# Attention scores on eight array tiles, with VectorE copying them out of single banks

**Profile.** How to read it: one execution, slowest core, us unless ns; L and a number is a source line. 1 busy time by engine, 2 the same in 40 slices (tenths; PEclk the granted TensorE clock), 3 DMA queues, 4 the chain that set the end, 5 groups by cost and what they waited for, 6 DMA issues and landing times. The chain is left out here.

```text
span 3659.1 us, 127418 instructions
## 1 busy us (share of the span) xinstructions
PE 3488.3 (95%) x51726; PEld 2482.9 (68%) x51726; DVE 3380.6 (92%) x5653; ACT 2975.8 (81%) x5323; POOL 2576.1 (70%) x3343
## 2 busy tenths in 40 slices
PE   0799999999999999999999999999799999999999
PEld 0588888888888878788888888888444444444444
DVE  9799999999999999999999999999699888888887
ACT  0799999999999989899999999998577777777774
POOL 1677777777777777677777777777555666665654
PEclk9999999999999999999999999999899999999999
DMA  9344444444434433333333333333333433443332
GB/s 396 109 136 124 115 132 133 119 121 133 131 118 123 127 87 101 84 104 104 97 90 104 104 94 94 104 101 83 119 140 145 155 155 146 154 155 144 154 155 84
DMA packets 497157, 464.06 MB, mean 127 GB/s; under 512 B 10176, under 2 KB 469824, under 8 KB 478144
## 3 DMA queue, kind: packets, MB, share of 16 engines
q1 hardware_dynamic: 496576, 455.92, 39.2%
HBM read 321.40 MB, written 134.48 MB: 125 GB/s over the span
## 5 line engine op out<-in xcount | busy, mean ns | idle before, releaser
L1080 POOL TENSOR_TENSOR sb_tf<-sb_cf 128x1024 f32<-128x1024 f32 x256 | 610.1, 2384 | 415.8 <-DVE sb_tl L1061 386.4
L527 PE MATMUL ps_t<-sb_ident,sb_d 128*108 128x128 f32 x4096 | 662.6, 284 | 8.2 <-ACT sb_pt L752 7.1
L574 PEld LDWEIGHTS ps_s<-sb_kf,sb_qb 128*64 128x64 f32 x16384 | 519.2, 138 | 170.4 <-issue 166.2
L703 DVE TENSOR_TENSOR sb_qb<-ps_q,sb_own_head 128x1024 f32<-128x1024 f32 x512 | 621.0, 1213 | 10.5 <-PE ps_q L509 10.4
L835 POOL TENSOR_TENSOR sb_erel<-sb_brel 128x288 f32<-128x288 f32 x512 | 351.2, 686 | 381.4 <-DVE sb_brel L645 379.7
L966 PE MATMUL ps_c<-sb_th,sb_wc_h 128*128 128x512 f16 x1536 | 586.7, 382 | 23.9 <-DVE sb_tl L1061 23.8
L574 PE MATMUL ps_s<-sb_kf,sb_qb 128*64 128x54 f32 x16384 | 585.8, 225 | 1.6 <-DVE sb_scores L676 1.6
L966 PE MATMUL ps_c<-sb_tl,sb_wc_h 128*128 128x512 f16 x1536 | 585.5, 381 | 0.0
L966 PE MATMUL ps_c<-sb_th,sb_wc_l 128*128 128x512 f16 x1536 | 585.3, 381 | 0.0
L865 POOL TENSOR_TENSOR sb_zl<-sb_zf,sb_zh 128x396 f16<-128x396 f32 x512 | 480.8, 939 | 78.1 <-ACT sb_zh L818 78.0
L851 POOL TENSOR_TENSOR sb_prod<-sb_rel,sb_shift 128x192 f32<-128x192 f32 x1024 | 502.5, 512 | 0.0
(11 more groups left out here) (136 smaller groups left out, 8282.4 us busy)
## 6 DMA issues: line engine op xcount, KB each, us to landing
sb_xb<-rows SPq DMA_DIRECT2D x128, 780.0 KB, 7.3
sb_xc<-x SPq DMA_DIRECT2D x64, 1280.0 KB, 5.3
sb_x<-rows SPq DMA_DIRECT2D x128, 512.0 KB, 4.0
x<-sb_x SPq DMA_DIRECT2D x128, 512.0 KB, 3.8
out<-sb_oc SPq DMA_DIRECT2D x64, 1024.0 KB, 3.9
sb_abuf<-rows SPq DMA_DIRECT2D x16, 2048.0 KB, 11.7
sb_st<-rows SPq DMA_DIRECT2D x64, 512.0 KB, 5.1
sb_raw<-wconv SPq DMA_DIRECT2D x1, 576.0 KB, 3.8
```

The lines of the kernel that those rows point to most:

```text
L527: last = pe.transpose(ps_t[0:KV, wj * 128:(wj + 1) * 128], d[:, at:at + KV], ident[:])
L574: last = pe.matmul(s_at, qb[:, qc:qc + QB], kf[:, kc:kc + KR], start=True, stop=True)
L703: dve.tensor_tensor(view(qb, 0, 128, vh * QBW + p * NW * QB, [[QB, NW], [QN, HEADS], [1, QN]]), view(ps_q, 0, 128, 0, [[QN, NW], [0, HEADS ...
L1080: pool.tensor_tensor(tf[:, k * TF:(k + 1) * TF], view(cf, 0, 128, c0 + ra * W, [[2 * W, PAIRROWS], [1, W]]), view(cf, 0, 128, c0 + rb * W, ...
```

**Starting point.**

| what | value |
|---|---|
| time, median of 3 | 3662.57 us |
| span of the profiled execution | 3659.1 us |
| TensorE matmul busy | 3488.3 us (95%) |
| VectorE busy | 3380.6 us (92%) |
| ScalarE busy | 2975.8 us (81%) |
| GpSimd busy | 2576.1 us (70%) |
| score matmuls (line 574) | 16384, 225 ns each as recorded |
| query copies (line 703) | 512, 1213 ns each |

**Computes.**

```python
qkv = jnp.einsum('bchw,oc->bohw', x, W_qkv)          # 4 heads of 32 channels
q, k, v = jnp.split(qkv, 3, axis=1)                  # q: 8x8 windows; k, v: 12x12 windows around them
attn = jnp.einsum('bnd,bmd->bnm', q * SCALE, k)
attn = attn + rel_pos_emb(q, rel_height, rel_width) + FIXED_MASK   # the mask leaves each query the keys of its own parity
attn = jax.nn.softmax(attn, axis=-1)
out = jnp.einsum('bnm,bmd->bnd', attn, v)
x = x + W_out @ out                                   # second layer: a 3x3 convolution, masked by tiles, plus bias
```

**Change tried.** Scores are computed for two heads at a time: two copies of the queries instead of four, each matmul over 64 partitions (two heads' channels) and 32 columns. The parity picks the column strip (32 partitions of the output), the pair of heads picks the row half of the array and one of two banks. A group has 32 matmuls in place of 16. There is one pair of banks for all groups: VectorE copies all 54 columns of the 8 slots to SBUF (three buffers), and everything after works from there; the next group's scores wait for that copy (`s_out`). The tables, the transposes' order and the views of the output matmuls follow the new layout.

```diff
-QB = C // 2
+HT = HEADS // 2
+RT = HT * DH
+QB = HT * QN
...
-            rel = sb("rel", 2 * PAIRS * 2 * RN, F32, pb)
...
-            sp_ = sb("scores", 2 * NS, F32, pb)
+            SC = PAIRS * KR
+            SBUFS = 3
+            sp_ = sb("scores", SBUFS * SC, F32, pb)
...
-            ps_s = [ps("ps_s0"), ps("ps_s1")]
+            ps_s = ps("ps_s", 1024)
...
+            def scores_at(n):
+
+                return view(sp_, 0, 128, n % SBUFS * SC, [[KR, PAIRS], [1, KN]])
...
                             if g == 0:
                                 pe.wait_ge(sem["qb_done"], (u + 1) * PAR)
                                 pe.wait_ge(sem["kf_done"], (u + 1) * PAR)
-                            need(pe, sem["s2_done"], n - 1)
+                            need(pe, sem["s_out"], n)
                             ub = slot % 2
-                            for pr in range(PAIRS):
-                                py, wj = divmod(pr, GW)
-                                for px in range(2):
-                                    p, w = 2 * py + px, GW * g + wj
-                                    s_at = ps_s[g % 2][px * QB:(px + 1) * QB, pr * KR:(pr + 1) * KR]
+                            for wj in range(GW):
+                                w = GW * g + wj
+                                for p in range(PAR):
                                     qc = ub * QBW + (p * NW + w) * QB
                                     kc = ub * KU + (p * NW + w) * KR
-                                    last = pe.matmul(s_at, qb[:, qc:qc + QB], kf[:, kc:kc + KR], start=True, stop=True)
+                                    for r in range(2):
+                                        own = slice(r * RT, (r + 1) * RT)
+                                        s_at = ps_s[p * QB:(p + 1) * QB, r * 512 + wj * KR:r * 512 + (wj + 1) * KR]
+                                        last = pe.matmul(s_at, qb[own, qc:qc + QB], kf[own, kc:kc + KR],
+                                                         start=True, stop=True)
                             last.then_inc(sem["s_mm"], 1)
...
                         if on(n, GT):
                             dve.wait_ge(sem["s_mm"], n + 1)
-                            need(dve, sem["prod_done"], n - 1)
-                            dve.tensor_copy(view(rel, 0, 128, b0 * PAIRS * 2 * RN, [[2 * RN, PAIRS], [1, 2 * RN]]),
-                                            view(ps_s[g % 2], 0, 128, KN, [[KR, PAIRS], [1, 2 * RN]])
-                                            ).then_inc(sem["rel_out"], 1)
+                            need(dve, sem["norm_done"], n - 2)
+                            dve.tensor_copy(view(sp_, 0, 128, n % SBUFS * SC, [[GW * KR, 2], [1, GW * KR]]),
+                                            view(ps_s, 0, 128, 0, [[512, 2], [1, GW * KR]])
+                                            ).then_inc(sem["s_out"], 1)
...
                         if on(n - 1, GT):
                             dve.wait_ge(sem["e_done"], n)
-                            need(dve, sem["norm_done"], n - 2)
-                            dve.tensor_tensor(by_pair(sp_, b1), view(ps_s[1 - g % 2], 0, 128, 0, [[KR, PAIRS], [1, KN]]),
+                            dve.tensor_tensor(scores_at(n - 1), scores_at(n - 1),
                                               view(erel, 0, 128, 0, [[KN, PAIRS], [1, KN]]), ALU.add
                                               ).then_inc(sem["s2_done"], 1)
...
-                            dve.tensor_tensor(view(qb, 0, 128, vh * QBW + p * NW * QB, [[QB, NW], [QN, HEADS], [1, QN]]),
-                                              view(ps_q, 0, 128, 0, [[QN, NW], [0, HEADS], [1, QN]]),
-                                              view(own_head, 0, 128, 0, [[0, NW], [1, HEADS], [0, QN]]), ALU.mult
+                            dve.tensor_tensor(view(qb, 0, 128, vh * QBW + p * NW * QB, [[QB, NW], [QN, HT], [1, QN]]),
+                                              view(ps_q, 0, 128, 0, [[QN, NW], [0, HT], [1, QN]]),
+                                              view(own_head, 0, 128, 0, [[0, NW], [1, HT], [0, QN]]), ALU.mult
                                               ).then_inc(sem["qb_done"], 1)
...
                         if on(n, GT):
-                            pool.wait_ge(sem["rel_out"], n + 1)
+                            pool.wait_ge(sem["s_out"], n + 1)
```

More of the change, by code:

```diff
@@ L94, in conv_preact_program @@
         shift = sb("shift", 2 * QS, F32)
-        own_head = sb("own_head", HEADS, F32)
+        own_head = sb("own_head", HT, F32)
         edge = sb("edge", 2 * STRIPS, F32)
@@ L383, in conv_preact_program @@
         with ExitStack() as pb:
-            names = ("zf_done", "zh_done", "zl_done", "q_mm", "k_mm", "kf_done", "qb_done", "s_mm", "rel_out", "prod_done",
+            names = ("zf_done", "zh_done", "zl_done", "q_mm", "k_mm", "kf_done", "qb_done", "s_mm", "s_out", "prod_done",
                      "b_done", "e_done", "s2_done", "max_done", "sub_done", "exp_done", "sum_done", "rcp_done",
@@ L516, in project, with transposes @@
                     last.then_inc(sem["k_mm"], 1)
-                def transposes(m, par, py):
-                    if py == 0:
+                def transposes(m, par, r):
+                    if r == 0:
                         pe.wait_ge(sem["norm_done"], m + 1)
@@ L525, in transposes @@
                     for wj in range(GW):
-                        at = par * DB + (py * GW + wj) * DSLOT - WK * wj
+                        at = par * DB + (r * GW + wj) * DSLOT - WK * wj
                         last = pe.transpose(ps_t[0:KV, wj * 128:(wj + 1) * 128], d[:, at:at + KV], ident[:])
@@ L599, in body @@
                             for p in range(PAR):
-                                py, px = divmod(p, 2)
                                 for hd in range(HEADS):
+                                    r, ht = divmod(hd, HT)
                                     o_at = ps_o[DH * hd:DH * hd + DH, p * 64:(p + 1) * 64]
                                     v_at = vf[0:KV, par * 512 + p * C + DH * hd:par * 512 + p * C + DH * hd + DH]
-                                    p_at = view(pt, 0, KV, par * 1024 + py * 512 + px * QB + hd * QN,
+                                    p_at = view(pt, 0, KV, par * 1024 + r * 512 + p * QB + ht * QN,
                                                 [[128, GW], [1, QN]])
@@ L638, in body @@
                         b1 = 1 - b0
-                        nn = slice(b0 * NS, (b0 + 1) * NS)
                         n8 = slice(b0 * PAIRS, (b0 + 1) * PAIRS)
-                        by_pair = lambda t, b: view(t, 0, 128, b * NS, [[KN, PAIRS], [1, KN]])
                         if on(n - 1, GT):
@@ L648, in body @@
                             dve.wait_ge(sem["exp_done"], n - 1)
-                            dve.tensor_reduce(ssum[:, n8], by_pair(sp_, b0), AX.X, ALU.add
+                            dve.tensor_reduce(ssum[:, n8], scores_at(n - 2), AX.X, ALU.add
                                               ).then_inc(sem["sum_done"], 1)
@@ L681, in body @@
                             need(dve, sem["sub_done"], n - 2)
-                            dve.tensor_reduce(smax[:, b1 * PAIRS:(b1 + 1) * PAIRS], by_pair(sp_, b1), AX.X, ALU.max
+                            dve.tensor_reduce(smax[:, b1 * PAIRS:(b1 + 1) * PAIRS], scores_at(n - 1), AX.X, ALU.max
                                               ).then_inc(sem["max_done"], 1)
@@ L773, in body @@
                             act.wait_ge(sem["sub_done"], n)
-                            act.activation(sp_[:, b1 * NS:(b1 + 1) * NS], sp_[:, b1 * NS:(b1 + 1) * NS], ACT.Exp,
+                            act.activation(scores_at(n - 1), scores_at(n - 1), ACT.Exp,
                                            scale=alpha[:, 0:1]).then_inc(sem["exp_done"], 1)
@@ L842, in body @@
                             pool.tensor_tensor(view(d, 0, 128, b0 * DB, [[DSLOT, PAIRS], [1, KN]]),
-                                               view(sp_, 0, 128, b0 * NS, [[KN, PAIRS], [1, KN]]),
+                                               scores_at(n - 2),
                                                view(srcp, 0, 128, b0 * PAIRS, [[1, PAIRS], [0, KN]]), ALU.mult
@@ L852, in body @@
                                     view(prod, 0, 128, ax * PAIRS * KS * QS, [[KS * QS, PAIRS], [QS, KS], [1, QS]]),
-                                    view(rel, 0, 128, b0 * PAIRS * 2 * RN + ax * RN, [[2 * RN, PAIRS], [1, KS], [1, QS]]),
+                                    view(sp_, 0, 128, n % SBUFS * SC + KN + ax * RN, [[KR, PAIRS], [1, KS], [1, QS]]),
                                     view(shift, 0, 128, ax * QS, [[0, PAIRS], [0, KS], [1, QS]]), ALU.mult)
@@ L857, in body @@
                             pool.wait_ge(sem["max_done"], n)
-                            pool.tensor_tensor(view(sp_, 0, 128, b1 * NS, [[KN, PAIRS], [1, KN]]),
-                                               view(sp_, 0, 128, b1 * NS, [[KN, PAIRS], [1, KN]]),
```

(3 more changed lines are left out.)

**Estimate beforehand.** The prediction took TensorE to bound both stretches at 4.82 us per group. Savings of 240 x 0.22 plus 272 x 0.33 made 143 us, giving 3520 us, range 3465 to 3630 us.

**Outcome.** The kernel now needs 1.2% less time.

The changed kernel takes 3619.25 us (median of 4 runs, 3609.51 to 3620.74) against 3662.47 us before: a ratio of 0.9878, 95% interval 0.9864 to 0.9892. That is 43 us saved, where 143 us were forecast. From the first score copy to the 241st the kernel before took 1153 us and the changed one takes 1156 us; all of the gain lies in the groups after that.

What follows compares the result with a forecast made beforehand.

Steps and rivals of the forecast that it cites:

- TensorE bounded the kernel before: Both stretches before the change: TensorE sets the pace at one group per 4.82 us, though VectorE is 99% and 93% busy.
- Eight tiles run the scores faster: Score matmuls: 64 on eight tiles take 0.53 us if the tile sets the pace, 0.65 us with issue and drains, against 1.07.
- The rival, that issue sets the pace: Score matmuls: issue costs 18.4 ns per pair, 64 take 1.18 us, 0.11 us more per group, about 3718 us; slower 0.12.
- TensorE needs about 4.4 us per group: TensorE's whole turn after the change: about 4.4 us per group with the scores at 0.65 us, against 4.82 us before.
- VectorE gets 0.18 us less: VectorE per group: query copy minus 0.53 us, score copy plus 0.30, bias add at most plus 0.05; net minus 0.18 us.
- The next bound comes at 4.60 (early) and 4.50 us (late) per group: Four engines at nearly equal load: about 4.60 us per group for the first 240 groups, 4.50 us for the other 272.
- The second bank is not missed: Scores wait for one copy instead of having a second bank; that copy ends early in VectorE's turn, over 3 us ahead.

**Why the prediction was wrong.**

**The main cause.** The kernel saved 43 us of the 143 us forecast, because the change took 0.31 us off TensorE's turn (scores 1.07 to 0.76 us) but brought two new costs, either of which alone holds most of the gain back. VectorE's bias add went from 447 to 793 ns when both of its inputs came to lie in SBUF. And the doubled number of score instructions brought gaps of about 1 to 2 us in TensorE's issue, 42.7 us of them from 100 to 1300 us; those over 0.6 us each ended just after a late packet of instructions had landed. Taking the add's first input from PSUM again gave 17 us, leaving out half of the score matmuls gave 22 us, and both together gave 169 us (3450.56 against 3619.25 us, with half of the scores missing). The measured 3619 us does lie in the stated range of 3465 to 3630 us, but only near its slow end; the range was wide, and the mechanism that was to bring 143 us brought less than a third of them.

**TensorE bounded the kernel before: right.** The kernel before, with half of its score matmuls left out and nothing else changed, took 3508.81 us instead of 3662.4 us, and the time per group fell both early (700 to 1100 us, 4.82 to 4.61 us) and late (1900 to 2300 us, 4.83 to 4.39 us).

**Eight tiles run the scores faster: right, the size too large.** The forecast reckoned that a tile takes one matmul per 67 ns whatever the others do, 0.53 us for 64 on eight tiles, and allowed 0.65 us. They took 0.76 us, 12 ns apart on the mean. That pace is no longer set by the columns in a tile: with half of the 64 streaming 2 columns instead of 54, they still took 0.70 us. The rival, that issue sets the pace, was right in kind (the runs do not tell the matmul from its weight load); its price of 18.4 ns, read from 32 output matmuls on four tiles, was not a price of issue, since 12 ns was reached here.

**TensorE needs about 4.4 us per group: this step failed.** The undisturbed turn is 4.51 us. In the early stretch a group took 4.79 us, and still 4.80 us when the add alone was relieved; 41.2 us of gaps over some 250 groups from 100 to 1300 us make up 0.17 us of that. The forecast had no term for the gaps, because the kernel before has none. The granted clock cost a little as well: it fell to half in seven short stretches from 100 to 1300 us, worth about 12 us of TensorE's time or 0.05 us per group (an estimate, the missing clock summed over windows of 10 us), and never in the kernel before. The rest of the way from 4.51 to 4.79 us was not broken down.

The gaps follow the number of instructions: with the add out of PSUM and 32 of the 64 gone they fall to 3.8 us from 100 to 1300 us; with 2 columns in place of 54 in those 32 they stay (45.9 us). They follow the data's traffic too: without 60 loads of 512 KB they fell from 41.2 to 22.5 us and the kernel from 3602.03 to 3572.44 us. The reason is that instructions themselves arrive by DMA (the page counts 540 packets of them, 8.85 MB, where it counted 412 and 6.75 MB) and come late behind the data. The changed kernel's trace shows it: at each of the 31 gaps over 0.6 us from 100 to 1300 us, TensorE went on 1.23 to 1.54 us after an instruction packet had landed, and these packets had started at the end of a dense stretch of data (DMA share 1.06 in the 1 us before, against 0.26 before other instruction packets). Why a packet's start is held back so long is open. The Trainium skill, in "Runtime: NRT & Kernel Launch", section "Instruction fetch mechanics", says that the sequencer fetches its instructions through a DMA queue of its own, in blocks of 16 KiB, and that this is mostly hidden. The packets agree (8.85 MB over 540 is 16.4 KB); that it is hidden held for the kernel before and not for this one, with 42.7 us of gaps.

**VectorE gets 0.18 us less: this step failed, and its sign was wrong.** The query copy (685 ns forecast, 679 measured) and the score copy (605 and 597) were right. The add was put at 0.05 us more at most, a figure that no row gave, and took 0.35 us more, so VectorE's three changed instructions rose by 0.11 us in sum. It is a collision with GpSimd, not a slower add: in the changed kernel single adds took 406 ns and the median 798, the slowest product took 737 ns against 519 before, and with the add's first input in PSUM the add is at 448 ns and no product over 524. The Trainium skill, in "SBUF — State Buffer", section "Who interferes with whom", states that a VectorE instruction with two SBUF inputs contends with a GpSimd instruction that reads SBUF, and that one with a single SBUF input, outside the two-port modes, does not. The durations here agree on both counts (798 and 448 ns).

One group shows it in the timeline of the changed kernel:

```profile
1702.05 0.80 DVE L682 TENSOR_TENSOR sb_scores<-sb_scores,sb_erel 128x288 f32<-128x288 f32 x1
```

```profile
1701.86 0.68 POOL L848 TENSOR_TENSOR sb_d<-sb_scores,sb_srcp 128x288 f32<-128x288 f32 x1 [0.29 <-DVE sb_srcp L667]
1702.49 0.73 POOL L857 TENSOR_TENSOR sb_prod<-sb_scores,sb_shift 128x192 f32<-128x192 f32 x1
```

The add starts while GpSimd's normalisation runs and ends 0.36 us after the next product has started; that product takes 0.73 us instead of 0.51. The durations fit each waiting for the other in turn; the trace does not show such a wait itself.

**The next bound comes at 4.60 (early) and 4.50 us (late) per group: too low.** With TensorE relieved alone (half of the score matmuls left out), the changed kernel ran at 4.74 and 4.60 us, with VectorE 99% busy early. With VectorE relieved alone (the add out of PSUM) it ran at 4.80 and 4.58 us, on TensorE's gaps and its 4.51 us. Only with both did it pass the forecast's mark (4.40 and 4.35 us). The forecast's base for VectorE, 4.76 us busy per group early, was itself too high: with TensorE relieved in the kernel before, the same instructions showed 4.58 us. This error and the one on the add worked against each other.

**The second bank is not missed: right.** The score matmuls now wait for one copy instead of having a second bank; from 100 to 1300 us the matmuls waited for that copy once, 0.4 us, and their weight loads three times, 1.8 us; from 1600 to 2400 us neither did.

**What to carry to other kernels.**

When an engine is relieved, price the next two bounds with the change already in them: a VectorE operation moved from PSUM to SBUF may meet GpSimd and cost both engines, and here 447 ns became 793. Splitting matmuls into more and smaller ones pays only until the instructions themselves are the price; count them, and look for idle time with no releaser in the middle of a run of matmuls, above all where the data's transfers are dense. If undoing either of two suspects gives little, undo both at once before ruling either out.

**What was not expected of the hardware.**

- Small matmuls on eight tiles started 12 ns apart on the mean, and 11 ns apart with half of them at 2 columns (0.70 us over 64): nearly the same for 54 columns as for 2. The pace is not even: in the group at 705.53 us the first 32 started within 0.22 us and the other 32 within 0.36 us.
- TensorE's issue can stop for up to 2.4 us with no semaphore in play. After the gap that ended at 219.56 us the granted clock fell as well, and TensorE ran at its lower level of 1.2 GHz (granted clock 0.50) for a while (windows of the changed kernel):

```profile
217.17:219.56 2.39, 0.00 (x0) 0.00 (x0) 1.85 (x4) 2.04 (x3) 1.81 (x3) 1.00 0.80 236
```

```profile
219.60:222.00 2.40, 2.40 (x19) 1.72 (x19) 2.07 (x5) 0.87 (x3) 1.31 (x2) 0.72 0.05 14
222.00:224.00 2.00, 2.00 (x43) 1.76 (x41) 2.00 (x4) 1.11 (x2) 2.00 (x4) 0.50 0.00 0
...
226.00:228.00 2.00, 2.00 (x24) 1.62 (x23) 1.97 (x6) 1.34 (x3) 1.04 (x2) 1.00 0.03 8
```

- VectorE's busy time per group fell from 4.76 to 4.58 us with the same instructions, when TensorE had less to do in the kernel before: a share of 99% busy (395.03 of 400 us) was no proof that VectorE was the bound.
